# Separate waits and another load order in an audio tower with a routed feed-forward stage

**Profiler page.** How to read it: one execution, slowest core, us unless ns; L and a number is a source line. 1 busy time by engine, 2 the same in 40 slices (tenths; PEclk the granted TensorE clock), 3 DMA queues, 4 the chain that set the end, 5 groups by cost and what they waited for, 6 DMA issues and landing times.

```text
span 282.9 us, 6113 instructions
## 1 busy us (share of the span) xinstructions
PE 244.0 (86%) x1950; PEld 226.0 (80%) x1950; DVE 164.2 (58%) x575; ACT 114.3 (40%) x201; POOL 159.7 (56%) x169
## 2 busy tenths in 40 slices
PE   4737999999865789899999999999999999999600
PEld 3736999999853469799999999999999999999400
DVE  1220046666788941677777777777777777778400
ACT  0100112222420760565555555656555565662300
POOL 4001012544667977156778668686776766826282
PEclk9995699999975555999999999999999999999955
DMA  7999999999210017123344334342233334422100
GB/s 258 277 305 340 306 355 287 387 245 351 51 36 20 9 46 216 42 37 59 57 72 76 52 60 76 57 76 53 51 60 59 58 59 63 61 24 28 11 0 0
DMA packets 22984, 33.08 MB, mean 117 GB/s; under 512 B 7234, under 2 KB 15930, under 8 KB 22954
## 3 DMA queue, kind: packets, MB, share of 16 engines
q1 hardware_dynamic: 12654, 21.47, 24.9%
q0 software_dynamic: 8640, 9.24, 19.2%
q10 hardware_dynamic: 1660, 1.98, 2.4%
HBM read 27.93 MB, written 6.21 MB: 121 GB/s over the span
## 4 chain that ended last, share of the span: by engine, by line
PE 60%; DMA 14%; issue 8%; POOL 7%; DVE 4%; ACTq 3%; POOLq 3%; ACT 0%; SPq 0%; DVEq 0%
PE bank L1115 18%; PE bank L1142 11%; PE bank L1125 9%; PE bank L914 8%; DMA out<-ln_all,put_row 8%; DMA b_sb<-in_b 5%; PE bank L1100 3%; POOL x_sb L490 3%; PE bank L958 2%; POOL xg_all L494 2%; POOL out L503 2%; PE bank L950 2%; PE bank L926 2%; POOLq L500 1%; PE bank L967 1%
## 5 line engine op out<-in xcount | busy, mean ns | idle before, releaser
L503 POOL DMA_INDIRECT out<-ln_all,put_row x45 | 71.6, 1592 | 37.7 <-ACT ln_all L631 14.3
L1115 PE MATMUL bank<-hn_all,x_sb 128*128 128x128 f32 x540 | 72.3, 285 | 0.0
L1115 PEld LDWEIGHTS bank<-hn_all,x_sb 128*128 128x128 f32 x540 | 67.3, 198 | 2.7
L619 ACT COPY x_sb<-w_sb 128x1158 f32 x45 | 51.8, 1158 | 20.8 <-DVE x_sb L871 19.1
L494 POOL DMA_INDIRECT xg_all<-t_rows,get_row x45 | 45.4, 1009 | 22.3 <-issue 10.7
L1142 PE MATMUL bank<-w_sb,tokw 128*128 x270 | 52.7, 331 | 2.8 <-ACT ln_all L631 1.6
L864 DVE TENSOR_SCALAR x_sb<-bank,x_sb 128x128 f32<-128x128 f32 x135 | 38.9, 344 | 23.3 <-PE bank L1125 23.3
L1142 PEld LDWEIGHTS bank<-w_sb,tokw 128*128 128x128 f32 x270 | 42.9, 190 | 5.2 <-issue 4.9
L625 ACT ACTIVATE x_sb<-x_sb 128x384 f32<-128x384 f32 x45 | 23.5, 523 | 40.8 <-DVE x_sb L864 40.7
L914 PE MATMUL bank<-tokw,x_sb 128*120 128x192 f32 x176 | 35.3, 364 | 5.0 <-DMA x_sb<-in_x 5.0
L871 DVE TENSOR_SCALAR x_sb<-bank,x_sb 128x128 f32<-128x128 f32 x135 | 38.6, 341 | 0.0
(11 more groups left out here) (147 smaller groups left out, 221.9 us busy)
## 6 DMA issues: line engine op xcount, KB each, us to landing
w_sb<-in_w SPq DMA_DIRECT2D x24, 384.0 KB, 14.8
x_sb<-in_x SPq DMA_DIRECT2D x7, 660.0 KB, 14.6
w_sb<-in_w SPq DMA_DIRECT2D x16, 288.0 KB, 13.4
t_rows<-hn_all SPq DMA_DIRECT2D x8, 90.0 KB, 1.8
xg_all<-t_rows,get_row POOLq DMA_INDIRECT x45, 3.1
out<-h SPq DMA_DIRECT2D x1, 720.0 KB, 5.6
out<-ln_all,put_row POOLq DMA_INDIRECT x45, 3.5
tokw<-in_tok_w ACTq DMA_DIRECT2D x1, 480.0 KB, 5.2
```

The costliest lines, as they stand in the source:

```text
L503: g.indirect_dma_start(out=out_rows, out_offset=bass.IndirectOffsetOnAxis(ap=put_row[:, m:m + 1], axis=0), in_=ysb[m % YS], in_offset=None ...
L619: a.copy(stage[j % STAGES], w_sb[:, bass.ds(number[j] * WE, STAGE)]).then_inc(s_stage, 1)
L1115: t.matmul(outs[p][:, m * SLOTS:(m + 1) * SLOTS], w[:, p * I + m * 128:p * I + (m + 1) * 128], xT[j % XTS][:, 0, :], start=(m == 0), stop= ...
```

**Old kernel.**

| what | value |
|---|---|
| time, median of 3 runs | 284.17 us (283.96 to 285.68) |
| the profiled execution: its own time, its span | 284.67 us, 282.9 us |
| TensorE matmul busy | 244.0 us, 86% of the span |
| VectorE, ScalarE, GpSimd busy | 164.2, 114.3, 159.7 us |
| TensorE's granted clock, slices 1 to 8 (each 7.07 us, tenths of full speed) | 9 9 9 5 6 9 9 9 |
| TensorE matmul busy in the same slices, tenths | 4 7 3 7 9 9 9 9 |
| DMA busy in the same slices, tenths | 7 9 9 9 9 9 9 9 |
| moved in all | 33.08 MB |
| loads of x (660 KB each) and of expert weights (384 KB each), issue to landing | 14.6 us, 14.8 us |

**Task.**

```python
h = patches @ W.T + b                                  # 960 x 1440 -> 960 x 192
n = layernorm(h); qkv = n @ W_qkv + b_qkv
h = h + softmax(q @ k.T / sqrt(192)) @ v               # inside each clip
x = layernorm(h); t = rmsnorm(x) * norm_scale
g = t @ gate_w.T + gate_b; top 4 of 16, softmax over them -> comb
u = t @ mlp1_w[e].T + mlp1_b[e]                        # 192 -> 768, each chosen expert
a = min(glu, 7) * sigmoid(1.702 * min(glu, 7)) * (clip(lin, -7, 7) + 1)
out = h + x + sum_e comb[e] * (a @ mlp2_w[e].T + mlp2_b[e])
```

**Patch.** Folding waits for the attention weights and the query/key bias alone; the expert bias is turned and copied later, in the first tile's round. The x loads of tiles 1 to 6 stand ahead of the first four experts' weights and tile 7 behind them. The additions of the second bias to h, which stood ahead of the copies of the transposed rows, are taken one after each copy. The landing counts are read four at a time.

```diff
-            for i in range(1, RING):
+            for i in range(1, TILES - 1):
                 load_tile(i)
-            for i in range(RING, TILES):
-                load_experts(REST * (i - RING))
-                load_tile(i)
-            for e in range(REST * (TILES - RING), E, REST):
+            load_experts(0)
+            load_tile(TILES - 1)
+            for e in range(REST, E, REST):
                 load_experts(e)
...
+            after = {}
+
             def scatter(m):
-                after = pool.value_load(owner[0:1, MT + m:MT + m + 1], min_val=1, max_val=MT + 1)
+                if m % EXPERTS_EACH == 0:
+                    c = min(EXPERTS_EACH, MT - m)
+                    for n, a in enumerate(nc.values_load_multi_w_load_instructions(
+                            owner[0:1, MT + m:MT + m + c], engines=[g.engine], min_val=1, max_val=MT + 1)[1]):
+                        after[m + n] = a
                 pool.wait_ge(s_yc, m + 1)
-                pool.wait_ge(s_landed, after)
+                pool.wait_ge(s_landed, after[m])
...
-            act.dma_start(qkb_sb[:, :], qk_b).then_inc(s_small, 16)
+            act.dma_start(qkb_sb[:, :], qk_b).then_inc(s_qkvw, 16)
...
+            def copy_bias():
+                dve.wait_ge(s_bias, 1)
+                biases = w_blocks[:, :, BIAS:STAGE].rearrange("p e q -> p q e")
+                d.tensor_copy(biases[:, 0:IC, :], ps_bias[:, 0:IC, :])
+                d.tensor_scalar(biases[:, IC:2 * IC, :], ps_bias[:, IC:2 * IC, :], 1.0, None,
+                                ALU.add).then_inc(s_biasc, 1)
+
             dve.wait_ge(s_const, 2)
-            dve.wait_ge(s_small, 16 * N_SMALL)
             dve.wait_ge(s_foldc, 4)
...
-            dve.wait_ge(s_bias, 1)
-            biases = w_blocks[:, :, BIAS:STAGE].rearrange("p e q -> p q e")
-            d.tensor_copy(biases[:, 0:IC, :], ps_bias[:, 0:IC, :])
-            d.tensor_scalar(biases[:, IC:2 * IC, :], ps_bias[:, IC:2 * IC, :], 1.0, None, ALU.add).then_inc(s_biasc, 1)
...
                 if i < TILES:
                     copy_key(i)
+                if i == 0:
+                    copy_bias()
+                    dve.wait_ge(s_small, 16 * N_SMALL)
...
-            dve.wait_ge(s_base, TILES)
-            for q in range(4):
+            def add_bias2(q):
+                if q == 0:
+                    dve.wait_ge(s_base, TILES)
                 dve.wait_ge(s_b2, q + 1)
...
             for j in range(XTS):
                 copy_xT(j)
+                add_bias2(j)
...
             def gate(i):
+                if i == 0:
+                    pe.wait_ge(s_small, 16 * N_SMALL)
                 pe.wait_ge(s_tTc, i + 1)
...
-            pe.wait_ge(s_small, 16 * N_SMALL)
-            pe.wait_ge(s_qkvw, 16)
+            pe.wait_ge(s_qkvw, 32)
             pe.wait_ge(s_const, 6)
             fold_weights()
...
                     value(i)
+                if i == 0:
+                    turn_bias()
```

More of the change, by code:

```diff
@@ L238, in audio_tower_kernel @@
         N_W = 2 * E + 2 * (E // REST)
-        N_SMALL = 6
+        N_SMALL = 5
         s_tokb = sem("s_tokb")
@@ L936, in fold_weights, with turn_bias @@
                         lambda c: qkb_sb[:, HC + c:HC + c + 1]).then_inc(s_fold, 1)
+            def turn_bias():
                 pe.wait_ge(s_b1, 16)
```

**Outcome.** New time over old: 0.9638, so faster.

| what | before | after |
|---|---|---|
| time, median (4 runs each) | 284.93 us (283.96 to 285.96) | 273.95 us (273.84 to 275.96) |
| ratio after / before | | 0.9638, 95% interval 0.9594 to 0.9682 |
| the profiled execution: its own time, its span | 284.67 us, 282.9 us | 273.97 us, 272.2 us |
| TensorE matmul busy | 244.0 us | 236.3 us |

A forecast was written before the change was run, and what follows sets the result against it. TensorE was taken to set the pace before the expert stage, so time saved at the start reaches the end. Terms 5.3 + 2.2 + 1.8 + 1.0 - 0.5 = 9.8, trimmed to 9 us: 275.0 us, range 271.5 to 279.0.

The forecast's parts named there:

- The wait: Before folding: waiting only for attention weights and query/key bias, landed at 17.9 us, starts folding about 5.3 us sooner.
- The clock: Folding and third embedding: with a one-microsecond idle gap the clock stays up, saving 1.8 us and 2.2 us.
- The rival reading: Folding and third embedding, useless-products run: saturated loads made them slow, so nothing changes, 284 to 285 us; no chance given.
- Reordering loads should cost nothing: Load queue: x of tiles six and seven comes well ahead of use, expert weights land before first read; cost nothing.
- The tail: Last scatters: reading landing counts by fours drops most register loads of about 0.29 us, partly hidden; gain 1 us.
- The moved bias additions: Second-bias additions moved behind the transposed copies: may cost 0.5 us.
- The strongest way to the other side: Load queue stands still for embeddings; late expert weights delay row stores and gathers, eating the gain: 285 us; within 1% 0.07.

The follow-up runs named there:

- the split alone: Kernel before, with only folding's own wait (attention weights and query/key bias) and the later turn of the expert bias; 288.07 us, ratio 1.0096.

**Why the total was right, and which steps of the prediction were not.**

The time was forecast at 275.0 us with a range of 271.5 to 279.0, and came out at 273.95, against 284.93 before. The main cause is one effect made of two parts of the change that need each other. Folding starts 5.2 us sooner (18.02 instead of 23.26 us) and TensorE, which no longer stands idle for 6.3 us, keeps its full clock through folding and the third embedding (1.00 from 14 to 28 us); together that puts it 10.1 us ahead. The new load order delivers x of the last two tiles in time for a TensorE that is 10 us ahead; with the old order the last of them landed at 62.5 us, 8 us after the 54.45 us at which it is now used. With the earlier folding alone the kernel took 288.07 us, slower than before; with all the rest but no earlier folding 286.75; with earlier folding and load order, and nothing else, 275.79.

**The wait: right in mechanism, and in size partly by luck.** The prediction put the landing of the query/key bias at 17.9 us and said that folding would start 5.3 us sooner; it was 5.24. Its sum took the start of the issue, 5.5 us, added 0.72 us of issue and then 11.7 us to land. But the profile counts the landing from the start of the issue: the load of the last x tile that was issued at 46.47 us with 18.93 us to land was used at 65.44. The rows thus gave 17.2 us and a gain of 6.0 us. In the changed kernel the bias took 12.4 us to land, which made up for the slip.

**The clock: right in mechanism, and a little short in size.** The sum had 2.2 us for the third embedding and 1.8 for folding. Measured were 2.25 (5.99 to 3.74 us in the timeline) and 2.4 (4.81 to 2.4 us). The granted clock stood at 0.50 between 21 and 28 us before and at 1.00 after. The rival reading, that the saturated loads slowed TensorE, fell: with useless products in the wait the clock stayed at 1.00 under the same traffic (a DMA share of 1.05), and the embedding took 3.74 us again; folding began 5.9 us late there and the fourth embedding only 0.9, so the clock was worth 5.0 us. So the same instructions met 0.50 behind 6.3 us of idling and 1.00 behind products of no use.

The prediction has the clock stay up behind a gap of one microsecond. The kernel before shows one such gap, ahead of its second embedding (TensorE's timeline, then the stretch of 7 to 14 us with the same columns as above):

```profile
12.77 3.84 PE L914 MATMUL bank<-tokw,x_sb 128*120 128x192 f32 x22 [1.04 <-DMA x_sb<-in_x]
```

```profile
7.00:14.00 7.00, 5.58 (x24) 5.00 (x23) 1.35 (x5) 1.28 (x1) 0.59 (x1) 1.00 0.92 274
```

Behind 1.04 us of idling the 22 products took 3.84 us, and the granted clock is 1.00 in that stretch and on to the last of them at 16.9 us. In the changed kernel it was 1.00 behind 1.14 us. It is not a sure gain, though: in two of the profiled variants, behind waits of 0.87 and 1.59 us, the third embedding took 5.42 us, and their times were 276.1 and 276.3 us instead of 274.

**"Reordering loads should cost nothing": the step that failed.** It treated the order as harmless, when the whole gain hangs on it. It asked only whether the new order delivers late (it does not: x of the last tile landed 15 us ahead of its use), and never whether the old one delivers early enough for a TensorE that runs 10 us ahead. In the kernel before, the load of the last x tile was issued at 44.66 us, behind twelve experts' weights, and landed at 62.5 us. In the run with earlier folding alone it was issued at 46.47 us, landed 18.93 us later, and TensorE used it at 65.44 us; the kernel before used it at 64.73 us. So before the change this load stood only about 2 us ahead of TensorE, with no wait in the trace to show it. In the changed kernel the same load was issued at 24.77 us, and the eighth embedding ran at 54.62 without waiting. The times to land lie far apart: the same 660 KB took 18.93 us behind twelve experts' weights, and 8.3 us in the changed kernel where x of tile 6 is issued ahead of all weights, at 16.9 us. No run here separates the order from the load on the engines.

**The tail: wrong by its whole term.** Reading the landing counts by fours was to give 1 us. With the counts read one at a time the ratio to before was 0.9637, with fours 0.9638 (medians 275.03 and 273.95 us, with runs that overlap from 273.60 to 276.11). The last five scatters take 7.4 us either way, 1.55 us of GpSimd and 0.30 of issue each. A read of 0.29 us stands in the chain of waits, but the queue makes it ahead of time, while GpSimd is at work on earlier scatters: in the kernel before the last of the 45 reads starts at 271.6 us, and the last scatter at 275.82.

**The moved bias additions: too small to settle.** 0.5 us was taken off for them. The whole change has a ratio of 0.9638, and the kernel with only the earlier folding and the load order, which has neither the moved additions nor the reads by fours, 0.9645, inside each other's intervals. The start of the expert stage shows two things that were not in the sum. From the first transposes to the first second-layer product it took 11.86 us instead of 12.39. In it the second set of products took 1.1 us less, since the clock returned earlier, which varies from kernel to kernel (1.50 to 2.72 us) and is luck. The stretch behind it, from the first products of 64 rows on, took 6.66 us instead of 6.05; it is 5.99 to 6.05 us in the four profiled kernels with the additions ahead of the copies and 6.20, 6.66, 6.70 and 6.72 in the four with them moved. That is near the forecast 0.5 us, but VectorE had finished the additions by 102.3 us, 5.7 us before that product, so it is not shown that they are the cause.

**The strongest way to the other side did not come, but it was looked for in the right queue.** It said that the load queue would stand still until embeddings end and that the late weights would eat the whole gain. The load queue did stand still, for 11.9 us in three waits for embeddings, and expert weights do land later: the DMA share stays at 0.96 until 77 us where it had been 0.28. The gathers nevertheless start 10.1 us sooner, at 91.30 instead of 101.42 us. The real danger stood in the same queue the other way round: x behind weights.

The total came out close in part by luck. Wait and clock were forecast at 9.3 us, and the expert stage began 10.1 us sooner. The load order's worth is hidden in a sum that silently took x to be there. The tail's missing microsecond was offset by folding, which gave 0.6 us more than forecast, and by the clock's earlier return (1.1 us), which was not forecast. Of the 10.7 us of span, 10.1 were won before the expert stage.

**What to carry to other kernels.**

When an engine is to start sooner, list what it reads further on and when each of those loads is issued and lands: a transfer that arrives just in time shows no wait in the profile (x of the last tile landed 2.1 us ahead of its use in the kernel before), and becomes the limit as soon as the engine is faster (6.49 us of wait for it with the earlier folding alone). To find it, add the time to land to the time of issue, and compare with the first use. Part of a change tested alone can then be slower than nothing, while the pair gives all of the gain, so undo parts from both ends before naming a cause. A wait ahead of dense products costs its own length (folding could start 5.24 us sooner here) and, when the clock falls with it, time in the products behind it (2.4 us in folding and 2.25 us in the third embedding). And the register reads of 0.29 us that GpSimd's queue made while GpSimd was still at work on earlier scatters cost nothing here: the last five scatters took 7.4 us with single reads and with reads by fours.

**What the runs showed of the hardware.**

- The clock can fall behind a much shorter stop than the 6.33 us of the kernel before. In two runs with stops of 0.87 and 1.59 us ahead of folding, folding ran at full clock and the third embedding at half clock for most of its length (5.42 instead of 3.74 us in the timeline); with stops of 0.99 and 1.14 us in two others it did not (3.74 us, at a granted clock of 1.00 from 21 to 28 us). What makes the difference is not shown. The changed kernel's own four runs show the same two levels: 273.84 to 273.97 us at a mean granted clock of 0.927 to 0.929, and 275.96 us at 0.917.
- Issuing a load is not always cheap: on SyncE many loads take 0.43 us to issue, but in the kernel with the split alone, at a DMA share of 1.06, two loads of weights took 5.82 us, from 32.34 us on, and the next load was issued at 38.20 us. What held them up is not shown.
- Two kernels that kept TensorE busy with useless 32-bit products show that each is two matmul instructions (76 for 38 and 48 for 24), which took 12.51 and 7.96 us at a granted clock of 1.00, 0.16 to 0.17 us each.
